# The first pair of sequences gets its own opening: coefficients per sequence, normalization on VectorE, waits per weight

### Which function is being tuned?

```python
x = x + _layernorm(_L0_attn_ref(_layernorm(x), W_qkv, b_qkv, W_proj, b_proj))
x = x + _layernorm(_L0_ffn_ref(_layernorm(x), W_r, W_k, W_v, mu_r, mu_k))
# attention: token i sees i itself and i - 1, i - 2, i - 4, ... i - 256 (10 keys), where they exist
attn = where(mask, einsum('bhtd,bhsd->bhts', q, k) * Dh ** -0.5, -inf)
out  = softmax(attn) @ v                 # then @ W_proj + b_proj
# feed-forward
r = sigmoid((mu_r * x + (1 - mu_r) * x_prev) @ W_r.T)
k = (mu_k * x + (1 - mu_k) * x_prev) @ W_k.T
out = r * (square(relu(k)) @ W_v.T)
```

### What does the change do?

The first slot is replaced by a `begin` of each engine. GpSimd computes the coefficients of pair 0 in two steps, one for each sequence. VectorE takes statistics of both sequences, normalizes both (ScalarE did), and then prepares the projection's weight; the rows of the projection's bias are made one slot later. ScalarE runs one Tanh on a constant at the start. TensorE waits for W_qkv alone, transposes the feed-forward weights between keys and values, and takes the queries of the second sequence between two chunks of scores. SyncE loads W_proj ahead of the feed-forward weights, and the one semaphore of the weights becomes three.

```diff
@@ -144,7 +144,9 @@
 
         x_loaded = [[sem(f"x_loaded{i}{s}") for s in range(2)] for i in range(2)]
         out_free = [sem(f"out_free{i}") for i in range(2)]
-        w_loaded, mixes_loaded = sem("w_loaded"), sem("mixes_loaded")
+        wqkv_loaded, wproj_loaded, wffn_loaded = sem("wqkv_loaded"), sem("wproj_loaded"), sem("wffn_loaded")
+        mixes_loaded = sem("mixes_loaded")
+        first_step, first_coef = sem("first_step"), sem("first_coef")
         pool_const, wT_ps = sem("pool_const"), sem("wT_ps")
         bp_step, mu_ready = sem("bp_step"), sem("mu_ready")
         ident_step = sem("ident_step")
@@ -199,15 +201,11 @@
             q, par = pair
             return q * 4 + (2 * par + h + 1)
 
-        def schedule(engine, slot):
-            slot((0, 0), None, None)
-            slot((0, 1), (0, 0), None)
+        first = (0, 0)
+        def schedule(engine, begin, slot):
+            begin()
             with engine.Fori(1, PAIRS // 2) as q:
                 slot((q, 0), (q - 1, 1), (q - 1, 0))
                 slot((q, 1), (q, 0), (q - 1, 1))
@@ -265,10 +263,10 @@
                   .then_inc(out_free[par], 16)
 
             load_batches((0, 0))
-            sp.dma_start(w_qkv[:, :], W_qkv).then_inc(w_loaded, 16)
+            sp.dma_start(w_qkv[:, :], W_qkv).then_inc(wqkv_loaded, 16)
+            sp.dma_start(w_proj[:, :], W_proj).then_inc(wproj_loaded, 16)
             for n, w in enumerate((W_r, W_k, W_v)):
-                sp.dma_start(w_ffn[:, n, :], w).then_inc(w_loaded, 16)
-            sp.dma_start(w_proj[:, :], W_proj).then_inc(w_loaded, 16)
+                sp.dma_start(w_ffn[:, n, :], w).then_inc(wffn_loaded, 16)
             load_batches((0, 1))
             load((1, 0))
             load((1, 1))
@@ -335,10 +333,28 @@
                 pool.wait_ge(mv_ready["ln1"], nth(pair, 1))
                 nc.gpsimd.tensor_tensor(negm1[par][:, :, :], mv["ln1"][:, :, :, 0], minus_one[:, :, :], ALU.mult)
                 nc.gpsimd.tensor_scalar(negm1_c[par][:, :, :], mv["ln1"][:, :, :, 0], -C ** -0.5, EPS_SHARE, ALU.mult, ALU.add)
-                scale("ln1", pairs(pair), slice(0, 2), mv["ln1"][:, :, :, 1], eps_col).then_inc(rstd_ready["ln1"], 1)
-                pool.wait_ge(rstd_ready["ln1"], pairs(pair))
+                scale("ln1", pairs(pair) - 1, slice(0, 2), mv["ln1"][:, :, :, 1], eps_col).then_inc(rstd_ready["ln1"], 1)
+                pool.wait_ge(rstd_ready["ln1"], pairs(pair) - 1)
                 nc.gpsimd.tensor_tensor(shift["ln1"][:, :, :], negm1[par][:, :, :], rstd["ln1"][:, :, :], ALU.mult)\
                   .then_inc(coef_ready["ln1"], 1)
+            def first_coef1(s):
+                at = slice(s, s + 1)
+                pool.wait_ge(mv_ready["ln1"], s + 1)
+                nc.gpsimd.tensor_tensor(veps["ln1"][:, at, :], mv["ln1"][:, at, :, 1], eps_col[:, at, :], ALU.add).then_inc(first_step, 1)
+                nc.gpsimd.tensor_tensor(negm1[0][:, at, :], mv["ln1"][:, at, :, 0], minus_one[:, at, :], ALU.mult).then_inc(first_step, 1)
+                pool.wait_ge(first_step, 3 * s + 2)
+                nc.gpsimd.tensor_tensor(rstd["ln1"][:, at, :], veps["ln1"][:, at, :], minus_half[:, at, :], ALU.pow).then_inc(first_step, 1)
+                pool.wait_ge(first_step, 3 * s + 3)
+                nc.gpsimd.tensor_tensor(shift["ln1"][:, at, :], negm1[0][:, at, :], rstd["ln1"][:, at, :], ALU.mult).then_inc(first_coef, 1)
+            def begin():
+                first_coef1(0)
+                first_coef1(1)
+                nc.gpsimd.tensor_scalar(negm1_c[0][:, :, :], mv["ln1"][:, :, :, 0], -C ** -0.5, EPS_SHARE, ALU.mult, ALU.add)\
+                  .then_inc(first_coef, 1)
+                slot((0, 1), first, None)
 
             def coef2(pair, s):
                 q, par = pair
@@ -432,7 +448,7 @@
                 if b:
                     residual1(b, 1)
 
-            schedule(pool, slot)
+            schedule(pool, begin, slot)
 
         @block.vector
         def _(dve):
@@ -447,16 +463,19 @@
             def prepare_projection():
 
                 nc.vector.memset(bp_rows[:, :, :], 0.0).then_inc(bp_step, 1)
+                dve.wait_ge(wproj_loaded, 16)
                 dve.wait_ge(mixes_loaded, 64)
-                dve.wait_ge(w_loaded, 80)
                 for n, (whole, total_, mean, less) in enumerate(((w_proj, w_sum, w_mean, wp_c), (bp_all, bp_sum, bp_mean, bp_c))):
                     nc.vector.tensor_reduce(total_[:, :], whole[:, :], AX.X, ALU.add).then_inc(wp_step, 1)
                     dve.wait_ge(wp_step, 3 * n + 1)
                     nc.vector.tensor_scalar(mean[:, :], total_[:, :], 1.0 / C, None, ALU.mult).then_inc(wp_step, 1)
                     dve.wait_ge(wp_step, 3 * n + 2)
                     nc.vector.tensor_scalar(less[:, :], whole[:, :], mean[:, :], None, ALU.subtract).then_inc(wp_step, 1)
-                    dve.wait_ge(wp_step, 3 * n + 3)
+                nc.vector.tensor_scalar(one_minus_mu[:, :], mu_col[:, :], -1.0, 1.0, ALU.mult, ALU.add).then_inc(mu_ready, 1)
+            def prepare_bias_rows():
+                dve.wait_ge(wp_step, 6)
                 nc.vector.tensor_copy(bp_part[:, 0, :], bp_c[:, :]).then_inc(bp_step, 1)
                 dve.wait_ge(bp_step, 2)
                 nc.vector.tensor_tensor(bp_rest[:, 0, :], bp_c[:, :], bp_part[:, 0, :], ALU.subtract).then_inc(bp_step, 1)
@@ -470,7 +489,22 @@
                 for n in range(3):
                     nc.vector.tensor_copy(bp_rows[32 * n:32 * n + 1, :, :],
                                           bp_part[32 * n:32 * n + 1, n, :].unsqueeze(1).broadcast_to([1, NJ, C]))
-                nc.vector.tensor_scalar(one_minus_mu[:, :], mu_col[:, :], -1.0, 1.0, ALU.mult, ALU.add).then_inc(mu_ready, 1)
+            def first_normalize(s):
+                dve.wait_ge(first_coef, s + 1)
+                for j in range(NJ):
+                    last = nc.vector.tensor_scalar(xn[s][:, j, :], x_sb[0][:, s, j, :], rstd["ln1"][:, s, j:j + 1],
+                                                   shift["ln1"][:, s, j:j + 1], ALU.mult, ALU.add)
+                last.then_inc(xn_ready, 1)
+            def begin():
+                statistics_x(first, 0)
+                statistics_x(first, 1)
+                first_normalize(0)
+                first_normalize(1)
+                prepare_projection()
+                slot((0, 1), first, None)
 
             def stats(n, pair, s, src):
 
@@ -485,8 +519,10 @@
                 q, par = pair
                 dve.wait_ge(x_loaded[par][s], q * 16 + 16)
                 if s == 0:
-                    if not isinstance(q, int) or 2 * q + par:
-                        dve.wait_ge(coef_ready["ln1"], q * 2 + par)
+                    if not isinstance(q, int) or 2 * q + par > 1:
+                        dve.wait_ge(coef_ready["ln1"], q * 2 + par - 1)
+                    elif par:
+                        dve.wait_ge(first_coef, 3)
                 stats("ln1", pair, s, lambda j: x_sb[par][:, s, j, :])
 
             def score_products(pair, s, chunk):
@@ -582,8 +618,8 @@
                     invert_sum(b, 1)
                 if f:
                     statistics_x(f, 1)
-                    if not b:
-                        prepare_projection()
+                    if not c:
+                        prepare_bias_rows()
                 if c:
                     gate(c, 0)
                     mix(c, 1)
@@ -598,7 +634,7 @@
                     gate(c, 1)
                     statistics_u(c, 1)
 
-            schedule(dve, slot)
+            schedule(dve, begin, slot)
 
         @block.scalar
         def _(act):
@@ -607,13 +643,12 @@
                 act.dma_start(mu_col[:, 0:1], mu_r.rearrange("(c a) -> c a", a=1)).then_inc(mixes_loaded, 16)
                 act.dma_start(mu_col[:, 1:2], mu_k.rearrange("(c a) -> c a", a=1)).then_inc(mixes_loaded, 16)
             act.dma_start(bp_all[:, :], b_proj.rearrange("(a c) -> a c", a=1).broadcast_to([P, C])).then_inc(mixes_loaded, 16)
-            act.wait_ge(wT_ps, 1)
-            act.wait_ge(mixes_loaded, 64)
-            for n, w in ((1, wk_t), (2, wv_t)):
-                nc.scalar.activation(w[:, :], ff_ps[:, n, :], ACT.Copy)
-            def prepare_gate_weights():
+            def prepare_ffn_weights():
+                act.wait_ge(wT_ps, 1)
+                for n, w in ((1, wk_t), (2, wv_t)):
+                    nc.scalar.activation(w[:, :], ff_ps[:, n, :], ACT.Copy)
                 act.wait_ge(mu_ready, 1)
                 nc.scalar.activation(wr_cur[:, :], ff_ps[:, 0, :], ACT.Copy, scale=mu_col[:, 0:1])
                 nc.scalar.activation(wr_prev[:, :], ff_ps[:, 0, :], ACT.Copy, scale=one_minus_mu[:, 0:1])
@@ -630,7 +665,7 @@
             def normalize_x(pair, s):
                 q, par = pair
                 if s == 0:
-                    act.wait_ge(coef_ready["ln1"], pairs(pair))
+                    act.wait_ge(coef_ready["ln1"], pairs(pair) - 1)
```

(53 more changed lines are left out.)

### What did one profiled run look like?

The page is one execution under the profiler, slowest core; times in us unless marked ns, Lnnn a source line. Parts: engine busy times, 40 slices in busy tenths (PEclk is TensorE's granted clock), DMA queues, the critical chain, the costliest instruction groups (busy, mean ns, idle before and its releaser), DMA issues.

```text
span 344.1 us, 6243 instructions
## 1 busy us (share of the span) xinstructions
PE 273.1 (79%) x1988; PEld 204.8 (60%) x2003; DVE 266.7 (78%) x685; ACT 245.5 (71%) x693; POOL 246.1 (72%) x343
## 2 busy tenths in 40 slices
PE   0667179979997899789987999699978997893760
PEld 0332178559864787378746885488557864792550
DVE  4488857888988988898889898989888978890141
ACT  0540236797699778977898699958997699659761
POOL 4100486649995999689976998699959995797314
PEclk9989659989999999999999999999999999999596
DMA  6012001100031003100310021101010011000101
GB/s 171 12 62 61 0 2 61 65 0 3 8 116 62 2 0 122 61 0 0 122 60 0 0 84 38 61 0 61 0 61 0 15 49 61 2 1 1 63 0 61
DMA packets 7216, 13.31 MB, mean 39 GB/s; under 512 B 1312, under 2 KB 2080, under 8 KB 7200
## 3 DMA queue, kind: packets, MB, share of 16 engines
q1 hardware_dynamic: 5216, 8.85, 7.4%
q10 hardware_dynamic: 1984, 4.26, 3.4%
HBM read 4.72 MB, written 4.19 MB: 26 GB/s over the span
## 4 chain that ended last, share of the span: by engine, by line
POOL 35%; PE 27%; ACT 19%; DVE 10%; issue 6%; DMA 2%; SPq 1%; POOLq 1%; DVEq 0%
POOL pv L240 17%; PE at_ps L842 8%; POOL ln_rstd L329 6%; ACT xn L624 5%; ACT xn L713 5%; POOL prob L368 4%; PE xk_ps L799 3%; PE q_ps L805 2%; DVE total L524 2%; PE sc_ps L818 2%; POOL ln_rstd L346 2%; ACT yn L627 2%; PE sc_ps L827 2%; PE xk_ps L864 2%; DVE qk L506 2%
## 5 line engine op out<-in xcount | busy, mean ns | idle before, releaser
L506 DVE SCALAR_TENSOR_TENSOR qk<-q_ps,b_col,k_sb 128x512 f32<-128x512 f32 (+2 forms) x192 | 102.2, 610 | 18.2 <-PE q_ps L805 18.2
L240 POOL TENSOR_TENSOR pv<-probT,v_sb 128x512 f32<-128x512 f32 (+2 forms) x118 | 98.5, 868 | 3.2 <-ACT probT L664 3.2
L842 PEld LDWEIGHTS at_ps<-ident,pv 128*128 128x128 f32 x640 | 73.9, 143 | 18.4 <-issue 9.5
L842 PE MATMUL at_ps<-ident,pv 128*128 128x128 f32 x640 | 82.1, 276 | 1.8 <-POOL pv L240 1.8
L368 POOL TENSOR_TENSOR prob<-prob,inv 128x640 f32<-128x640 f32 x16 | 24.7, 1543 | 36.3 <-DVE inv L527 35.6
L231 DVE TENSOR_TENSOR pv<-sc_ps,v_sb 128x512 f32<-128x512 f32 x64 | 40.0, 677 | 5.5 <-PE sc_ps L827 5.1
L818 PE MATMUL sc_ps<-qk,head_sum 128*32 128x512 f32 (+1 forms) x384 | 38.0, 526 | 2.2 <-DVE qk L506 2.2
L624 ACT ACTIVATE un<-u,ln_shift,ln_rstd 128x128 f32<-128x128 f32 x64 | 26.4, 484 | 8.8 <-POOL ln_shift L362 8.8
L346 POOL TENSOR_TENSOR ln_rstd<-ln_var,minus_half 128x4 f32<-128x4 f32 x16 | 16.3, 1017 | 22.6 <-ACT xn L713 22.6
L329 POOL TENSOR_TENSOR ln_rstd<-ln_veps,minus_half 128x4 f32<-128x4 f32 (+1 forms) x24 | 29.9, 1248 | 1.9
L864 PE MATMUL xk_ps<-wr_cur,xe 128*128 128x128 f32 x128 | 27.5, 299 | 4.7 <-ACT v_sb L654 4.0
(11 more groups left out here) (92 smaller groups left out, 558.4 us busy)
## 6 DMA issues: line engine op xcount, KB each, us to landing
x_sb<-in_L_attn_x SPq DMA_DIRECT2D x16, 256.0 KB, 2.8
x_res<-x_sb ACTq DMA_DIRECT2D x8, 512.0 KB, 2.9
out<-o_sb SPq DMA_DIRECT2D x7, 512.0 KB, 2.8
out<-o_sb SPq DMA_DIRECT2D x2, 256.0 KB, 2.0
w_qkv<-in_L_attn_W_qkv SPq DMA_DIRECT2D x1, 192.0 KB, 3.9
w_ffn<-in_L_ffn_W_r SPq DMA_DIRECT2D x1, 64.0 KB, 4.2
bp_all<-in_L_attn_b_proj ACTq DMA_DIRECT2D x1, 64.0 KB, 6.2
w_ffn<-in_L_ffn_W_k SPq DMA_DIRECT2D x1, 64.0 KB, 4.3
```

The source lines that it names most:

```text
L240: last = eng.tensor_tensor(pv[s][:, n, js:js + blocks, :].rearrange("p j (h d) -> p (j h) d", d=DH), probT[s][:, w, jt * H:(jt + blocks) * ...
L506: last = nc.vector.scalar_tensor_tensor(qk[s][:, n, jt, pt], q_ps[:, jt, pt], b_col[:, 0:1], k_sb[s][:, js, ps], ALU.add, ALU.mult)
L842: last = nc.tensor.matmul(at_ps[s][:, jt, :], pv[s][:, m, js, :], ident2[:, P - a:2 * P - a], start=start and m == groups[n][0] and jt == ...
```

### How long did it take before?

| what | value |
|---|---|
| median of three runs | 344.95 us |
| the profiled execution: its own time, its span | 345.84 us, 344.1 us |
| busy in the span: PE, DVE, ACT, POOL | 79%, 78%, 71%, 72% |
| chain that ended last, by engine: POOL, PE, ACT, DVE | 35%, 27%, 19%, 10% |
| first work of PE | 9.16 us |
| PE busy and granted clock, 9 to 27 us | 12.10 of 18.00 us, 0.91 |
| PE busy and granted clock, 35 to 45 us | 2.82 of 10.00 us, 0.59 |

### Faster or slower?

Faster: a run takes 0.55% less time than it did.

The changed kernel takes 342.49 us (median, 340.8 to 343.78) against 343.80 us for the kernel before in the same comparison; the ratio is 0.9945 with a 95% interval of 0.9926 to 0.9964. That is 1.9 us of 343.8 (1.2 to 2.5 by the interval), about half of the 3.5 us that were forecast. The two medians by themselves differ by 1.3 us; the runs of one kernel spread over up to 3 us, so the ratio with its interval is used here. The profiled execution of the changed kernel took 342.69 us, with a span of 340.9 us.

A forecast was written before the change was run, and what follows sets the result against it. The prediction took the start, up to the first pair's products, as a latency chain with TensorE slow; sequence 0's products starting 3.5 us earlier gave 344.95 - 3.5 = 341.4 us, 8 times in 10 between 339.6 and 343.9.

The forecast's parts named there:

- the 3.5 us that were forecast: Whole kernel: the products of sequence 0 start 3.5 us earlier, near 14.2 us, and this lead reaches the end.
- a chain of latencies on a slow TensorE: First pair: a latency chain, with keys and queries at 1.7 to 2.1 us each, against about 1.0 later.
- the forecast's own terms: Sequence 0 after statistics: GpSimd 1.9 us, normalization 1.0, transposes 1.1, copy 0.6, keys 2.1, queries 1.7, hand-overs of 0.1.
- other work: Ahead of sequence 1's queries on TensorE: transposes, keys, weight transposes, values and two chunks of scores, ending near 21.9 us.
- the bias rows: VectorE: 2.3 us of work moves into a 3.34 us gap ahead of the value products and costs nothing.
- ScalarE's table load: Start of the kernel: the table load leaves the path; no size given.
- the order is unchanged: After sequence 1's products, forecast 3.0 to 4.3 us before 26.65 us: the order from there stays as before.
- the sum: Whole kernel: 344.95 us before, less 3.5 us, gives 341.4 us.
- the way to the slow side: Loop's first turns: TensorE loses clock and the gap no longer hides the bias rows, 5 us back, 346.5 us; slower: 0.05.
- the likeliest case: Whole kernel: 341.4 us, with the 3.5 us lead kept and no loss to the clock.
- The chance of 0.82: Whole kernel: faster by over 0.5% at 0.82; within 0.5% at 0.13; slower at 0.05.
- The wait for W_proj at 9.03 us: Start, kernel before: TensorE idles until W_proj lands at 9.03 us, then transposes three weights the first pair doesn't need.

### Why was the prediction half right?

Pair 0 is sequences 0 and 1; its products are VectorE's products of queries and keys, which the scores, the maxima, the softmax and the value sums follow. A lead is by how much a step starts earlier than in the kernel before.

**Main cause.** The kernel is faster because the first sequence leaves its layer norm earlier: GpSimd computes its coefficients without waiting for the second sequence, and VectorE normalizes it by 8.6 us, where ScalarE did so by 12.04. With this part alone undone the kernel took 345.27 us against 345.11 for the kernel before (ratio 1.0015, 0.9986 to 1.0044), and the changed kernel's ratio is 0.9945 (0.9926 to 0.9964). In the trace this part is worth 2.3 us at the products of sequence 0 and again 2.3 us at those of sequence 1, about half of the lead of 4.5 us there. The rest of the change kept a lead of 2.2 us at that place, which shrank to 0.5 us at pair 1 through the same slow steps that are told below; so the kernel needs the earlier norm to be faster, but the norm is not the whole lead. The split of the coefficients and the move to VectorE were not undone one by one, nor was TensorE's new order of queries and scores.

**What bounds the start.** The prediction called the first pair a chain of latencies on a slow TensorE, and that holds. It put the score products of sequence 0 at 14.2 us, 3.5 us earlier; they start at 14.44, 3.3 us earlier. GpSimd's coefficients, VectorE's normalization (1.13 us for four blocks), the transposes (1.09) and the keys (2.04) took what was forecast to a tenth or two. Starting from the end of the statistics at 5.6 us the forecast's own terms reach 14.0 us, and six hand-overs of 0.1 us would have made it 14.6; 14.2 counts only two.

**The second sequence.** Forecast were 23.6 us with TensorE slow and 22.8 or less if it speeds up earlier; that range was given as 3.0 to 4.3 us, though 22.8 us is 3.9 us earlier. The products start at 22.12, 4.5 us earlier and outside the range. Queries were expected to wait until 21.9 us behind other work; they started at 20.96 us, right behind the products of sequence 0. TensorE was faster from the keys of sequence 1 on, which took 1.12 us at 15.94 us. Before, these keys ran from 23.01 us on, where the granted clock was 0.65 (22 to 26 us): they took 1.89 us and held the queries until 24.90, 0.8 us after the products of sequence 0 had ended, and the queries took 1.72 us against 1.07 now. By these rows the 1.3 us by which the lead grew from sequence 0 to sequence 1 came from TensorE's speed.

**The bias rows, the table load and the loads.** As forecast, the bias rows fit into VectorE's gap ahead of the value products (0.74 us of it is left), and no load held the later start of the loop. ScalarE's table load, 1.28 us, is done at 4.1 us instead of standing at 8.55 us; but it was not on the path before, as the forecast had it, because ScalarE then waited another 0.24 us for TensorE's transposes of the weights. The Trainium skill, in "ScalarE: Activation LUTs" under "What ACT_TABLE_LOAD costs", gives about 1283 ns for the load, and this case's trace has 1283 ns.

**The step that failed** is the sentence that from the second products on "the order is unchanged", and the sum that carried a lead of 3.5 us to the end on it. The order is unchanged, the durations are not. The lead was 4.5 us at the products of sequence 1, 3.3 us at the maxima and 2.2 us at the first products of pair 1 (53.63 against 51.44 us), and that remainder fits the 1.9 us that were measured. The last sixteen score matmuls ran at 27.66 us, where the granted clock was 0.50 (26 to 32 us), and took 2.83 us; before, they ran at 32.18 us at a clock of 1.00 (32 to 35 us) and took 1.60. In 45 to 49 us it was still 0.50, so eight value sums took 1.71 instead of 0.97 us and the keys of pair 1 took 1.23 instead of 0.86; before, this work came just as the clock was back. The prediction named the clock as the way to the slow side, but looked for it in the loop and left it out of the likeliest case; it bit in the first pair, for half of the lead at sequence 1. Against the lead of sequence 0, which is what the sum went by, TensorE's speed first added 1.3 us and then took 2.3, so 3.3 us became 2.2. Two things that were not foreseen make the 341.4 us look closer than the sum was: the lead at sequence 1 was 1 us larger than the 3.5 us carried on and made up for part of the loss, and in the comparison the kernel before took 343.80 us and not the 344.95 that the sum started from; from 344.95 us the ratio gives 343.1. The chance of 0.82 went to a gain of over 0.5%; the ratio of 0.9945 is only just that, and its interval reaches from 0.4 to 0.7%.

That the clock takes the lead is shown by runs with TensorE kept busy, in their traces more clearly than in their times. With 13 idle-time matmuls added to the first pair of the changed kernel the clock was 1.00 from 25 to 38 us, the score products of pair 1 started at 47.81 us instead of 51.44, and the ratio to the kernel before was 0.9845 (0.9799 to 0.9891), clear of the 0.9945 (0.9926 to 0.9964) of the change alone. With 10 such matmuls in the kernel before the ratio was 0.9947 (0.9922 to 0.9971), and its products of pair 1 started at 51.34 us. Between the two filled kernels the lead fell only from 4.1 to 3.5 us, where without fillers it fell from 4.5 to 2.2. The quotient of the two ratios is 0.990, or 3.5 us, near what the prediction had summed; its interval (0.984 to 0.995) also holds the 1.9 us of the kernels without fillers, so in time the difference is not shown.

The Trainium skill, in "TensorE: Matmul & The Clock Gate" under "HAM oscillation — how this bites in real kernels", tells of waits for data between bursts of matmuls, after which TensorE starts its next burst slow. This case agrees, with waits for VectorE in place of loads: TensorE was busy for 1.51 us of the 4 from 22 to 26 us in the changed kernel and its clock was 0.50 in the next 6; with fillers it was busy for 3.85 us of the 4 and the clock stayed at 1.00.

**TensorE's own part.** With the wait for all weights and their transposes put back in front, the first products started 0.54 us later and those of pair 1 no later (51.32 against 51.44 us). At the products of sequence 1 the delay was still there (22.67 against 22.12 us); it vanished as the value sums and the keys of pair 1 then ran in part at a clock that had risen (1.41 and 0.86 us against 1.71 and 1.23). The time was 343.76 us against 345.11 for the kernel before (ratio 0.9977, 0.9942 to 1.0013), which parts it neither from the changed kernel nor from the kernel before, so what this part is worth in time stays open. The wait for W_proj at 9.03 us, which the prediction put first, would by itself have held up TensorE's first transposes, which now start at 8.72 us, by only 0.3 us.

### What carries over to other kernels?

A lead won in a prologue must be followed step by step to the loop, with each step of TensorE priced at the clock that it will meet after the shift: here 3.3 us became 4.5 and then 2.2. If TensorE waits for other engines in the prologue, a few matmuls into an idle PSUM bank, sized to end before the awaited data, can be worth as much as the reordering: in the changed kernel they brought the ratio from 0.9945 to 0.9845, in the kernel before from 1 to 0.9947. They were tried only in the first pair. To shorten such a prologue, start with the smallest piece that lets the next engine go, and give it to an engine that is idle; this kernel did both at once, and each alone was not measured.

### What was not expected of the hardware?

- TensorE was busy for all of the time from 45 to 49 us in the changed kernel, mostly with matmuls in transpose mode (the value sums are such too), and the granted clock was 0.50 throughout. With fillers in its waits a low stretch began while the twelve transposes of the probabilities ran (0.57 in 38 to 39 us, 0.50 in 39 to 41) and was over at 42 to 43 us (1.00).
- The same program's time varied from 340.8 to 343.8 us at mean clocks of 0.934 to 0.949, which is more than the effect of the change. In the last gate matmuls the low clock ended after two of the eight steps in the profiled execution of the changed kernel, after five in that of the kernel before with fillers, and not within the eight in those of the kernel before and the other three variants.
- Fillers of 5.3 us of TensorE's time, in front of the transposes of the probabilities, delayed nothing: the transposes still waited 2.19 us for GpSimd behind them.
- The granted clock does not show TensorE's slow start. It was 1.00 in the rows of 9 to 15 and of 15 to 22 us of the changed kernel, but the same two matmuls for the keys took 2.04 us at 10.65 us and 1.12 us at 15.94 us.
